# Attention edges in another order, and another order of loads, stores and table work at the end of L0's experts

**Profile.** The page is one execution under the profiler, slowest core; times in us unless marked ns, Lnnn a source line. Parts: engine busy times, 40 slices in busy tenths (PEclk is TensorE's granted clock), DMA queues, the critical chain, the costliest instruction groups (busy, mean ns, idle before and its releaser), DMA issues. The chain is left out here.

```text
span 1748.1 us, 29087 instructions
## 1 busy us (share of the span) xinstructions
PE 1235.6 (71%) x8210; PEld 885.2 (51%) x8211; DVE 1240.0 (71%) x2883; ACT 358.5 (21%) x831; POOL 908.7 (52%) x914
## 2 busy tenths in 40 slices
PE   1666758788877599995724766666666655899990
PEld 0365634444433499993513333343433324799990
DVE  5988569888988677775556888766666687544445
ACT  1202500000000144442500111110111102344440
POOL 2000077777772166662067777777777720455540
PEclk9655669999999599997755988977777767899995
DMA  5052021231140144445289533333333327122227
GB/s 128 13 211 90 7 49 32 34 108 32 36 128 11 38 138 133 134 135 161 82 304 341 124 107 107 107 106 107 106 107 107 107 69 255 52 72 69 69 66 229
DMA packets 83433, 188.49 MB, mean 108 GB/s; under 512 B 21146, under 2 KB 39825, under 8 KB 82682
## 3 DMA queue, kind: packets, MB, share of 16 engines
q0 software_dynamic: 38960, 86.81, 18.9%
q1 hardware_dynamic: 44382, 100.68, 18.0%
HBM read 156.44 MB, written 31.39 MB: 107 GB/s over the span
## 5 line engine op out<-in xcount | busy, mean ns | idle before, releaser
L1851 POOL DMA_INDIRECT windows_ring<-z_table,tables_src_i x415 | 400.6, 965 | 201.8 <-issue 124.2
L1875 PE MATMUL windows_part<-windows_ring,windows_prob 128*125 128x257 f32 x830 | 319.2, 520 | 152.0 <-DVE windows_acc L1968 135.4
L1875 PEld LDWEIGHTS windows_part<-windows_ring,windows_prob 128*125 128x125 f32 x830 | 181.9, 247 | 289.0 <-issue 266.9
L947 POOL DMA_INDIRECT gat_edges_ring<-h_table,gcn_ids_src_i x256 | 244.1, 953 | 82.3 <-issue 77.7
L978 PE MATMUL gat_edges_ps_sum<-gat_edges_payload,gat_edges_hi_hot 128*125 128x500 f32 x512 | 238.8, 623 | 58.0 <-DVE gat_edges_payload L1061 57.9
L1616 PEld LDWEIGHTS L_ffn_ps_h<-L_ffn_xs_t,L_ffn_w_now 128*128 128x128 f32 x1728 | 212.0, 196 | 17.2 <-DVE L_ffn_w_now L1685 6.1
L1616 PE MATMUL L_ffn_ps_h<-L_ffn_xs_t,L_ffn_w_now 128*128 128x128 f32 x1728 | 216.7, 280 | 5.5 <-DVE L_ffn_xs_t L1690 3.6
L1573 POOL DMA_INDIRECT L_ffn_xs<-x_rows,L_ffn_from_i x108 | 120.9, 1120 | 166.6 <-DVE L_ffn_from_i L1189 134.3
L1626 PE MATMUL L_ffn_ps_y<-L_ffn_w_all,L_ffn_hidden_s 128*128 x864 | 204.3, 380 | 0.0
L1584 POOL DMA_INDIRECT y_rows<-L_ffn_y,L_ffn_to_i x108 | 127.1, 1177 | 147.8 <-DVE L_ffn_y L1702 147.8
L1968 DVE TENSOR_TENSOR windows_acc<-windows_part,windows_acc 125x257 f32 x415 | 176.8, 426 | 21.0 <-issue 5.8
(11 more groups left out here) (404 smaller groups left out, 1453.9 us busy)
## 6 DMA issues: line engine op xcount, KB each, us to landing
windows_dst_line<-dst_line_dram SPq DMA_DIRECT2D x24, 576.0 KB
gcn_hi_line<-hi_line_dram SPq DMA_DIRECT2D x26, 512.0 KB, 4.6
L_ffn_attr<-in_edge_attr_dram SPq DMA_DIRECT2D x50, 250.0 KB
L_ffn_w_all<-in_L_ffn_W_dram SPq DMA_DIRECT2D x24, 512.0 KB, 10.2
gat_edges_hi_line<-hi_line_dram SPq DMA_DIRECT2D x32, 250.0 KB
windows_ring<-z_table,tables_src_i POOLq DMA_INDIRECT x415, 2.8
L_ffn_y_back<-y_rows SPq DMA_DIRECT2D x12, 448.0 KB
gat_edges_ring<-h_table,gcn_ids_src_i POOLq DMA_INDIRECT x256, 2.4
```

What stands on the lines that cost most here:

```text
L947: pool.indirect_dma_start(ring[:, slot, u, :], None, c.h_table, at).then_inc(gathered[slot], 16)
L1851: pool.indirect_dma_start(ring[:, s, u, :], None, c.z_table, at).then_inc(gathered[s], 16)
L1875: ins = pe.matmul(part[bank][:, 0:D + 1], prob[:, half, u, :], ring[:, s, u, 0:D + 1], start=True, stop=True)
```

**Starting point.**

| What | us |
|---|---|
| Median of three runs (1741.27 to 1749.62) | 1747.85 |
| The profiled execution, and its span | 1749.92, 1748.1 |
| First attention-edge gather issued | 217.88 |
| Sums of the attention edges read (L1099) | 561.26 |
| Last expert rows' scatter issued (L1584) | 801.86 |
| Last copy of L0's end out of PSUM (L1424) | 876.93 |
| First gather of the window stage (L1851) | 883.65 |

**Reference program.**

```python
x = x + _L0_gnn_ref(_layernorm(x, axis=-1), batch0, edge_index, 64, ...)
x = x + _L0_ffn_ref(_layernorm(x, axis=-1)[None], ...)[0]
x = x + _L1_gnn_ref(_layernorm(x, axis=-1), edge_attr_64, L1_gnn_W, L1_gnn_A, src, dst)
x = x + _L1_ffn_ref(_layernorm(x, axis=-1)[None], ...)[0]

# _L0_ffn_ref: 32768 attention edges choose two of four experts for each node
e = jax.nn.leaky_relu(a_src[src] + a_dst[dst], negative_slope=0.2)
ee = jnp.exp(e - e_max[dst])
msg = h[src] * alpha[:, :, None]
agg = jax.ops.segment_sum(msg, dst, num_segments=M).reshape(M, HEADS * NUM_EXPERTS) + b_gat
...
out = out + g[..., None] * (hh @ W2[ei] + b2[ei])

# _L1_gnn_ref: the table of rows z, and one logit per edge
z = h @ W.T
logits = z_src @ a_src + z_dst @ a_dst + e_feat @ a_e
```

**Modification.** In the attention edges VectorE's turn takes the logits of batch i, the compare of batch i + 2, the look-up of batch i + 1, and then the payload of batch i itself. In `ToZ` the edge table's transposes and copy stand behind the groups; all row loads are issued ahead of all stores, with four buffers instead of three; VectorE normalizes the last two groups and copies their products out of PSUM, which ScalarE did; TensorE runs 32 warm matmuls once group 0's rows are there (24 before, behind the table) and four in each group. In the first graph block VectorE normalizes the last two groups.

```diff
-YS = 3
+YS = 4
...
-    def end(self, v, link, xl, x, g):
+    def end(self, v, link, xl, x, g, ready=None):
...
-                            ALU.subtract, ALU.mult).then_inc(self.xl_ready, 1)
+                            ALU.subtract, ALU.mult).then_inc(ready or self.xl_ready, 1)
...
# block_gcn, VectorE
-                    if g:
+                    if 1 <= g <= early:
                         norm.turn_over(v, link, g - 1)
-                norm.turn_over(v, link, groups - 1)
+                for g in range(early, groups):
+                    norm.end(v, link, c.xl, c.x, g, norm.late_ready)
...
# block_gat_edges, VectorE
                 def step(i, k, rounds):
 
-                    compare((k + 1) % 2, rounds * (16 * S2 // 2) + 16 * ((k + 1) // 2 + 1))
+                    logits(i, k % 2, k % S2, rounds * (16 * G2) + 16 * G2)
+                    if not isinstance(i, int) or i + 2 < B2:
+                        compare(k % 2, rounds * (16 * S2 // 2) + 16 * (k // 2 + 2))
                     low(i + 1, (k + 1) % S2)
-                    find(i, k % 2, k % S2)
-                    logits(i, k % 2, k % S2, rounds * (16 * G2) + 16 * G2 * (k // S2 + 1))
-                    if not isinstance(i, int) or i:
-                        payloads(i + (-1), (k - 1) % 2, (k - 1) % S2)
+                    find(i + 1, (k + 1) % 2, (k + 1) % S2)
+                    payloads(i, k % 2, k % S2)
...
                 last, s, slot = B2 - 1, (B2 - 1) % 2, (B2 - 1) % S2
-                find(last, s, slot)
-                payloads(last - 1, 1 - s, slot - 1)
                 high(last, s)
...
# ToZ.sync
         for g in range(groups):
             load(g)
-            if g >= 4:
-                store(g - 4)
-        for g in range(groups - 4, groups):
+        for g in range(groups):
             store(g)
...
# ToZ.tensor
-        c.tables.tensor(pe, c)
         pe.wait_ge(y_ready, seen)
-        keep_warm(pe, c, self.warm, 24)
+        early = groups - 2
...
+        pe.wait_ge(self.wt_ready, 1)
+        pe.wait_ge(gathered[0], 16 * 2 * len(PARTS))
+        keep_warm(pe, c, self.ps_wa, 32)
         for g in range(groups):
-            turn_group(pe, c, self.turn, self.norm.xl_ready, self.turn_free, self.turned, g)
+            if g < early:
+                turn_group(pe, c, self.turn, self.norm.xl_ready, self.turn_free, self.turned, g)
+            else:
+                turn_group(pe, c, self.turn, self.norm.late_ready, self.turn_free, self.turned, g, NODE_GROUPS[early][0])
+            keep_warm(pe, c, self.ps_wa, 4)
             if g:
                 product(g - 1)
-            else:
-                pe.wait_ge(self.wt_ready, 1)
         product(groups - 1)
+        c.tables.tensor(pe, c)
...
# ToZ.scalar
-            if 1 <= g <= groups:
+            if 1 <= g <= early:
                 norm.apply(act, c.xl, c.x, g - 1)
             if 2 <= g <= groups + 1:
                 turn_back(g - 2)
-            if g >= 3:
+            if 3 <= g < early + 3:
                 keep(g - 3)
...
# ToZ.vector
-        c.tables.vector(v, link, c)
+        early = groups - 2
+
+        def take(g):
+            if g >= ZS:
+                v.wait_ge(self.z_out[g % ZS], 16 * len(PARTS) * (g // ZS))
+                v.wait_ge(self.kept, g - ZS + 1)
+            for j in range(*NODE_GROUPS[g]):
+                v.wait_ge(self.z_summed, j + 1)
+                if j == NODE_GROUPS[early][0]:
+                    v.wait_ge(self.z_copied, j)
+                v.tensor_copy(self.z[:, g % ZS, j % 4, 1:ZF], self.z_banks[j % len(self.z_banks)][0:P, 0:ZF - 1]).then_inc(self.z_copied, 1)
...
-            if g:
+            if 1 <= g <= early:
                 norm.turn_over(v, link, g - 1)
-            if g >= ZS:
-                keep(g - ZS)
-        norm.turn_over(v, link, groups - 1)
-        for g in range(groups - ZS, groups):
+            if g > ZS:
+                keep(g - ZS - 1)
+        for g in range(early, groups):
+            norm.end(v, link, c.xl, c.x, g, norm.late_ready)
+        for g in range(groups - ZS - 1, early):
             keep(g)
+        for g in range(early, groups):
+            take(g)
+            keep(g)
+        c.tables.vector(v, link, c)
```

**Estimate beforehand.** GpSimd's gathers pace the edges, so only their end shortens; L0's end loses waits, then runs at TensorE's and VectorE's group pace. Gains 6 + 10 = 16 us give 1732 us, 1724 to 1742 in 8 of 10 cases.

**Effect.** Change in run time: -0.88%.

The changed kernel takes 1728.64 us (median of five runs, 1727.73 to 1733.79); the kernel before, run beside it, takes 1746.01 us (1741.27 to 1749.62). The ratio is 0.9912, with a 95% interval of 0.9887 to 0.9937: faster, by 11 to 20 us by that interval; the medians lie 17.4 us apart. The profiled execution took 1728.64 us, with a span of 1726.8 us.

The account below looks back on a forecast made before the run.

Parts of the forecast that it names:

- The edges: Attention edges' end: one payload, not two, stands ahead of VectorE's last logits, so the sums end about 6 us earlier.
- one step that brings nothing: Attention edges' end: TensorE multiplies the second last batch while VectorE prepares the last; part of the 6 us.
- The sum for L0's end: L0's end: last product near 863 us instead of 877 us, less the table's 2 us and some more; put at 10 us.
- one deduction that did not come: L0's end: the table's transposes, maximum and copy, now at the end, give back 2 us.
- a slow first product: L0's end: first product of 3.65 us where a fast one takes 1.91 us; may take some more off the gain.
- The table: L0's end: with the edge table last, additions start about 5 us earlier; its work at the end gives back 2 us.
- The loads: L0's end: the 7.62 us wait for group 4's rows, loaded behind a store, goes.
- TensorE's pace: L0's end: TensorE needs about 4.3 us a group plus 0.9 us of warm matmuls, against VectorE's 5.4 us.
- half a microsecond: First graph block's end: it is TensorE's, so VectorE ending two groups there brings half a microsecond at most.
- The way to slower: L0's end: clock stays low, about 11 us a group, about 1758 us in all; slower by over 0.5% given 0.04.

**Why the prediction was right.**

The prediction was 1732 us, 6 us from the attention edges and 10 us from L0's end; measured were 1728.64 us against 1746.01 us, 17.4 us less. **The main cause is that VectorE no longer waits in L0's end for row loads that stood behind a store in SyncE's queue (7.8 us) and for the edge table's rows (5.2 us), and that one payload fewer stands ahead of the last logits of the attention edges (5.3 us).** Each number is the growth of its own stretch when that part alone was put back. In L0's end the two make 13 us, and the stretch was shortened by 11.6 us, from 81.8 to 70.2 us. Other parts of the change seem to cost time there: with the stores alone put back between the loads, VectorE's first addition and the last copy lay 62.15 us apart, 1.8 us more than before the change (60.38 us). The warm matmuls in the groups are the part that is shown to cost time (below); how the 1.8 us divide is not shown.

**The edges: right in size, with one step that brings nothing.** The prediction held that GpSimd's gathers, one each 1.25 us, pace the turns, that only the end can be shortened, because one payload instead of two stands ahead of the last logits, and that it is worth 6 us. The stretch fell by 6.0 us: VectorE reaches the last logits 4.0 us after the last gather's issue and not 9.9 us. With the old order of VectorE's turn put back it was 10.9 us; the stretch grew by 5.3 us, since the gathers took 1.5 us less, from first to last, in that trace; they took 320.9 us in the same order before, so the order is not what made them faster. The prediction also counted on TensorE multiplying the second last batch while VectorE prepares the last one. That is so, but it was so before: in both kernels VectorE makes the last payload inside TensorE's last stretch of 13.68 us, and from the last logits to the read of the sums are 12.6 us in both.

**The sum for L0's end: one deduction that did not come.** The prediction put the last product 14 us earlier, took off 2 us for the table's work at the end and some more for a slow first product, and so came to 10 us. Counted from the last scatter, the last product ended 11.6 us earlier (63.3 us against 75.0 us): the additions began 0.6 us later than it assumed, and the groups took 1.6 us more than it assumed, with the clock low into the first product. That is about what it had taken off for the slow product. The table's work took nothing off, and so the 10 us were 1.6 us too few.

**The table: right at the start, wrong at the end.** The prediction said that the additions would begin about 5 us earlier; they began 9.7 us after the last scatter instead of 15.1 us, and with the table put back in front 14.6 us, with L0's end 5.2 us longer. The 2 us that the table was to give back at the end did not show: from the last copy out of PSUM to the first gather of the window stage are 6.34 us with the table behind the groups and 6.34 us with it in front. Its maximum and copy take 0.68 and 0.69 us and end at 859.04 us, and up to 858.82 us SyncE is still issuing the last stores.

**The loads: right in kind.** The prediction took the 7.62 us wait for group 4's; it is the sixth group's (group 5 counted from 0). Its load stood behind the first group's store, and that store waits for products that are copied out some 27 us after the first addition. With the stores put back between the loads the wait was 7.57 us where it had been 7.62 us, and L0's end grew by 7.8 us. The kernel with the stores put back has the four buffers of the changed kernel, so what the fourth buffer brings is not shown. Perfetto Trace Analysis in the Trainium skill, section Sequencer Loop, describes a sequencer as reading one instruction after another; the rows agree as far as they go, since with the stores put back the held-up load was issued at 829.91 us, right behind the store of 829.12 us.

**TensorE's pace: right, and the warm matmuls were its price.** The prediction charged 0.9 us a group for the four new warm matmuls and placed the last product 52 us after the first addition; it came at 53.6 us (856.96 less 803.35 us). Without these matmuls L0's end is 4.0 us shorter still, 66.25 us. They kept no clock up: the first product is slow with them and without them (2.81 and 2.95 us), and the later products take 1.91 us without them too. VectorE's ending of the last two groups brings nothing in L0's end, because TensorE is the later one there (in the changed kernel the last group's rows are normalized by 842.26 us, and TensorE comes to them at 851.36 us): with ScalarE ending them the last copy came 53.2 us after the first addition, against 54.2 us. For the first graph block the prediction allowed half a microsecond, and this was not tried by itself; in kernels that share that block's new form the first edge gather was issued anywhere between 214.3 and 224.1 us, so a single profile cannot show so small a gain.

**The way to slower did not come.** It had the granted clock low through all the groups, at 11 us a group. In the changed kernel the clock was full while TensorE turned the first group over (1.07 us), fell in the warm matmuls behind that and stayed low through the turning of the second group (1.90 us) into the first product; it rose within that product and was full in the groups behind it, as these windows show (columns: stretch and length, busy times of TensorE's matmuls and weight loads, VectorE, ScalarE and GpSimd, granted clock, DMA share and rate):

```profile
816.50:817.40 0.90, 0.84 (x8) 0.84 (x9) 0.90 (x4) 0.01 (x1) 0.00 (x0) 1.00 1.03 287
822.80:826.10 3.30, 3.30 (x12) 2.36 (x13) 3.16 (x15) 0.88 (x3) 0.00 (x0) 0.50 0.07 22
826.10:827.50 1.40, 1.40 (x5) 1.08 (x4) 1.36 (x4) 1.40 (x4) 0.00 (x0) 0.50 0.00 0
827.50:828.80 1.30, 1.30 (x7) 1.08 (x6) 1.30 (x4) 1.30 (x4) 0.00 (x0) 0.83 0.00 0
832.00:836.00 4.00, 4.00 (x21) 3.41 (x20) 3.93 (x11) 3.30 (x9) 0.00 (x0) 1.00 0.39 120
```

0.50 is the level of 1.2 GHz and 1.00 that of 2.4 GHz; 0.83 is the mean of a stretch in which the clock rose. TensorE had been idle for 3.6 us up to 822.73 us, just ahead of the second window, and it worked without a gap from there through the last. TensorE: Matmul & The Clock Gate in the Trainium skill, section Part 1: The HAM clock gate, says that the clock gate follows how busy the engine has been and knows these two levels; the windows agree with both.

**What to carry to other kernels.**

A load that waits for nothing should not stand behind a store that waits for the end of the pipeline in the same queue: here that order alone, with the same four buffers, made the difference between 78.0 and 70.2 us. Work whose data come late and whose result is needed late belongs behind the work whose data are there already (5.2 us here). Before warm matmuls go into a loop, see whether TensorE is the engine that the end waits for: there they cost their own time, 4.0 us here, and what the clock gives back has to be read from the products' durations.

**What the runs showed of the hardware that was not expected.**

The 32 warm matmuls ahead of the groups, 9.04 us of TensorE's time in the changed kernel, did not carry the clock to the first product: it took 2.4 to 3.1 us in all six kernels with these matmuls, the changed one and the five with one part altered, where a later one takes 1.91 us. Two gaps lie in between, in the six traces 2.5 to 6.0 us long: TensorE waits for the normalized rows of the first group before it turns them over, and before it turns the second group over for ScalarE's copy of the first. The gap's length alone does not tell the clock behind it: turning the first group over took 1.07 us after a gap of 4.07 us in the changed kernel (granted clock 1.00) and 1.93 us after one of 3.08 us in the kernel without warm matmuls in the groups (granted clock 0.50). Whether fewer warm matmuls ahead of the groups, or none, would do was not tried.
